# Expert tiles of a mixture-of-experts layer: 64 tiles of two blocks and 7 of one block in place of 71 of two

### What is the reference?

```python
x = x + attention(xn) + moe(xn)            # xn = layernorm(x), x is (8, 1024, 256)
# moe: 8192 tokens, 8 experts, 2 chosen per token, D = 256, FF = 1024
logits = xf @ router_w.T                   # softmax, top 2, weights normalised
capacity = int(1.25 * N * K / E) + 1       # 2561 rows at most per expert
h = silu(einsum('ech,ehf->ecf', buf, w1))  # buf: each expert's rows, in order
out_buf = einsum('ecf,efh->ech', h, w2)
combined = sum over the 2 choices of out_buf[expert, slot] * k_prob   # then + xn
```

### Which lines change?

- The loop keeps 71 tiles, but tiles 0 to 63 (PT) have two blocks and tiles 64 to 70 have one. `blocks(t)`, `done(t)` and `ring(t)` give the number of blocks of a tile and the semaphore values that follow from it. All tile code uses `blocks(t)`: one gather, one transpose, one y_scale, one add per block; hidden matmuls with 128 moving columns instead of 256 in tiles of one block (still 48 of them); 24 instead of 48 matmuls in `expert_out`; silu and the split over 256 columns instead of 512.
- The table now lists first each expert's pairs of full or partly filled blocks, expert by expert, and then the odd block of each expert that has one. With these inputs there are 64 pairs and 4 odd blocks, so tiles 64 to 67 hold the odd blocks and tiles 68 to 70 have nothing.
- The table is computed with one partition per tile (a column of tile numbers against 16 entries), in 27 operations over 1 to 256 elements in place of 17 over 8 to 568; 12 of the 27 don't wait for their result. Two PE transposes (`table_turn`, in the tail before the last product of the first half of the attention, "ab3") turn the two columns into a row in PSUM, as a new member "tab" of the ring of banks, and `table_read` on DVE copies them to `tab`, after the drains of "ab0" to "ab2". The waits for `tab_ready` become waits for that read.
- `iota_i` has 32 columns instead of 256.

```diff
-MT = (N * TOPK + E * (TS - 1)) // TS
+PT = N * TOPK // TS
+MT = (N * TOPK + E * (P - 1)) // P - PT
+def blocks(t):
+    return 2 if t < PT else 1
+def done(t):
+    return sum(blocks(k) for k in range(t))
+def ring(t):
+    return 16 * sum(blocks(k) for k in range(t % XR, t + 1, XR))
...
+TAIL = [w for u in ATTN for w in (attn("tab") if u[1] == "ab3" else []) + [u]]
...
 def rows_turn(sp, t):
-            sp.wait_ge(rows_in[t % XR], (t // XR + 1) * 32)
+            sp.wait_ge(rows_in[t % XR], ring(t))
...
-            for a in range(2):
+            for a in range(blocks(t)):
...
+        def table_turn(pe, phase, b):
+            dst = small_ap(phase, "attn", "tab", b, pe)
+            pe.wait_ge(tab_found, 1)
+            for k in range(2):
+                mm = nc.tensor.transpose(dst[0:1, k * P:(k + 1) * P], tab_col[:, k:k + 1], ident32[:, :])
+            mm.then_inc(attn_filled, 1)
...
             q_features(pe, b, 1, 0)
+            if not body:
+                table_turn(pe, phase, b)
             attend(pe, phase, b, HT - 1)
...
+            n = blocks(t) * P
...
-                                big[j][:, i2 * TS:(i2 + 1) * TS],
+                                big[j][:, i2 * n:(i2 + 1) * n],
                                 we[:, bass.ds(e * EXPERT + (k * 2048 + wl * 1024 + c * P), P)],
-                                moe_xT[t % XT][:, xl * KC + k, :], ...
+                                moe_xT[t % XT][:, xl * KC + k, 0:n], ...
...
 def expert_out(pe, t, u, first):
-            for a in range(2):
+            for a in range(blocks(t)):
...
 def add_out(t, u):
-                hold(pool, my_read, t * 2 + 2)
-                for a in range(2):
+                hold(pool, my_read, done(t + 1))
+                for a in range(blocks(t)):
...
             for t in range(HT - 1):
                 attend_drain(dve, phase, b, t)
+            if not body:
+                table_read(dve, phase, b)
             constant_part(dve, b, 1)
...
+        def table_read(dve, phase, b):
+            src = drain(dve, phase, "attn", "tab", b)[0:1, 0:2 * P].rearrange("p (k t) -> p k t", k=2)
+            v.tensor_copy(tab[:, :, :], src[:, :, 0:MT]).then_inc(attn_read, 1)
```

More of the change, by code:

```diff
@@ L68 @@
 PREP = [u for u in BODY if u[0] == "prep"]
[L69 to L72, removed]
+ATTN = [u for u in BODY if u[0] == "attn"]
+TAIL = [w for u in ATTN for w in (attn("tab") if u[1] == "ab3" else []) + [u]]
+PER = {"prep": len(PREP), "attn": len(ATTN)}
 SMALL_BANKS = 3
@@ L82, in reader, with uses, same @@
     return "act" if name in ACT_READS else "dve"
+def uses(part, b):
+    return PREP if part == "prep" else TAIL if b == B - 1 else ATTN
 def reads(use, b):
-    same = [u for u in (PREP if use[0] == "prep" else TAIL) if reader(u[1]) == reader(use[1])]
-    return b * len(same) + same.index(use) + 1
+    def same(part):
+        return [u for u in part if reader(u[1]) == reader(use[1])]
+    return b * len(same(PREP if use[0] == "prep" else ATTN)) + same(uses(use[0], b)).index(use) + 1
 SEQ = ([(u[0], u[1], 0) for u in PREP]
@@ L1462, in tile_table @@
+            size, upto, used, start, step = take(G), take(G, G), take(G), take(G + 1), take(G)
+            col, pairs, place_, past, hits = take(1), take(1), take(1), take(2, G), take(2)
+            wrap = take(1)
             dve.wait_ge(vsum_ready, B)
             dve.wait_ge(vp_ready, 2 * B)
[L1464 to L1466 removed]
@@ L1467, in tile_table @@
[L1467 to L1472, removed]
@@ new lines, in tile_table @@
+            ch.step(v.tensor_scalar(col, tok_f[:, 0:1], -float(N), None, ALU.add))
+            ch.link(v.tensor_copy(iota_f, iota_i[:, :]))
+            ch.step(v.tensor_scalar(start[:, 0:E], iota_f[:, 0:E], float(RROWS), None, ALU.mult))
+            ch.step(v.tensor_tensor(upto, down(iota_f[:, 0:G], G), across(iota_f[:, 0:G], G), ALU.is_le))
+            ch.link(v.tensor_scalar(edge, iota_f[:, 0:K], float(TS), None, ALU.mult))
+            ch.link(v.tensor_tensor(over, across(cnt, K), down(edge, G), ALU.is_gt))
@@ new lines, in tile_table @@
+            ch.link(v.tensor_reduce(found, over, AX.X, ALU.add))
+            ch.step(v.tensor_tensor(size[:, E:G], found[:, E:G], found[:, 0:E], ALU.subtract))
+            ch.step(v.scalar_tensor_tensor(start[:, E:G], found[:, 0:E], float(TS), start[:, 0:E], ALU.mult, ALU.add))
+            ch.step(v.memset(start[:, G:G + 1], float(TRASH)))
+            ch.link(v.tensor_scalar(size[:, 0:E], found[:, 0:E], 2.0, None, ALU.mult))
+            ch.link(v.tensor_tensor(upto, upto, down(size, G), ALU.mult))
@@ new lines, in tile_table @@
+            ch.link(v.tensor_reduce(used, upto, AX.X, ALU.add))
+            ch.step(v.tensor_scalar(pairs, used[:, E - 1:E], 0.5, float(PT), ALU.mult, ALU.min))
+            ch.link(v.scalar_tensor_tensor(start[:, 1:], used, -float(P), start[:, 1:], ALU.mult, ALU.add))
+            ch.step(v.tensor_tensor(step, start[:, 1:], start[:, 0:G], ALU.subtract))
+            ch.link(v.scalar_tensor_tensor(place_, pairs, col, col, ALU.min, ALU.add))
+            ch.link(v.tensor_scalar(past[:, 0, :], used, place_, None, ALU.is_le))
```

80 lines of the change are left out of this document (45 added, 35 removed).

### Where does the old version spend its time?

One profiled execution on the slowest core, in us unless ns is written; L12 is line 12 of the kernel. 1 busy time (PEld: TensorE's weight loads), 2 busy tenths in 40 slices (PEclk: granted clock), 3 DMA queues, 4 the chain that ended last, 5 costly groups with the idle time before them and its releaser, 6 DMA issues.

```text
span 1386.2 us, 38134 instructions
## 1 busy us (share of the span) xinstructions
PE 1202.6 (87%) x14334; PEld 976.1 (70%) x14334; DVE 839.0 (61%) x1942; ACT 627.9 (45%) x1108; POOL 715.1 (52%) x660
## 2 busy tenths in 40 slices
PE   4678787878787878439899999999999999999997
PEld 2545464646454546228788888888888888888886
DVE  6789988999998886834344344344344444434432
ACT  4567776777776767323232332333233233233222
POOL 3327272727272727442555555555555555555553
PEclk9889987999998978569999999999999999999998
DMA  4105050606050406079644444444444444444451
GB/s 148 47 33 184 32 184 32 185 32 184 33 184 32 154 32 215 2 226 284 187 78 78 74 72 79 76 69 79 76 73 77 76 77 75 73 74 76 78 73 16
DMA packets 156139, 133.73 MB, mean 96 GB/s; under 512 B 93825, under 2 KB 144258, under 8 KB 154946
## 3 DMA queue, kind: packets, MB, share of 16 engines
q1 hardware_dynamic: 122338, 95.58, 24.2%
q0 software_dynamic: 33632, 35.71, 16.3%
HBM read 61.83 MB, written 52.61 MB: 83 GB/s over the span
## 4 chain that ended last, share of the span: by engine, by line
PE 70%; DVE 18%; issue 5%; ACT 4%; DMA 1%; POOL 1%; SPq 0%; DVEq 0%; ACTq 0%; POOLq 0%
PE bank L953 27%; PE bank L969 26%; DVE area L1342 4%; PE bank L777 3%; PE bank L805 3%; PE bank L836 3%; DVE area L1244 2%; PE bank L822 2%; PE bank L862 2%; PE bank L741 1%; PE bank L716 1%; DVE area L1367 1%; DVE area L1374 1%; DVE area L1236 1%; DVE area L1333 1%
## 5 line engine op out<-in xcount | busy, mean ns | idle before, releaser
L953 PE MATMUL bank<-area 128*128 128x256 f16 x3408 | 388.6, 275 | 21.0 <-DMA area<-xg 17.1
L1488 DVE TENSOR_SCALAR area<-area 128x512 f16<-128x512 f32 x284 | 128.5, 452 | 425.1 <-ACT area L642 421.8
L969 PE MATMUL bank<-area 128*128 x3408 | 383.5, 273 | 0.0
L953 PEld LDWEIGHTS bank<-area 128*128 x3408 | 335.6, 99 | 62.8 <-issue 21.8
L969 PEld LDWEIGHTS bank<-area 128*128 128x128 f16 x3408 | 333.3, 98 | 38.7
L1146 POOL DMA_INDIRECT out_dram<-area,mt x142 | 228.8, 1611 | 236.2 <-ACT area L652 209.7
L1062 POOL DMA_INDIRECT slot_table<-area x128 | 147.4, 1151 | 215.3 <-DVE dump_f L1321 174.4
L642 ACT ACTIVATE area<-bank 128x512 f32<-128x512 f32 x284 | 169.5, 597 | 191.7 <-PE bank L953 191.2
L652 ACT ACTIVATE area<-bank,mt 128x256 f32<-128x256 f32 x142 | 59.5, 470 | 329.5 <-PE bank L969 329.5
L1490 DVE SCALAR_TENSOR_TENSOR area<-area 128x512 f16<-128x512 f32 x284 | 196.7, 693 | 9.8
L1139 POOL DMA_INDIRECT xg<-xn_split,mt x142 | 143.0, 1007 | 45.8 <-issue 42.7
(11 more groups left out here) (177 smaller groups left out, 1371.6 us busy)
## 6 DMA issues: line engine op xcount, KB each, us to landing
area<-in_w_dram SPq DMA_DIRECT2D x32, 512.0 KB, 6.0
experts_split<-area SPq DMA_DIRECT2D x32, 512.0 KB, 4.1
area<-experts_split SPq DMA_DIRECT2D x8, 2048.0 KB, 8.0
area<-in_x_dram SPq DMA_DIRECT2D x16, 512.0 KB, 7.1
xn_split<-area SPq DMA_DIRECT2D x16, 512.0 KB, 2.9
out_dram<-area SPq DMA_DIRECT2D x32, 256.0 KB, 5.1
xg<-xn_split,mt POOLq DMA_INDIRECT x142, 2.9
area<-xg SPq DMA_TRANSPOSE x142
```

The costliest lines, as they stand in the source:

```text
L953: mm = nc.tensor.matmul(big[j][:, i2 * TS:(i2 + 1) * TS], we[:, bass.ds(e * EXPERT + (k * 2048 + wl * 1024 + c * P), P)], moe_xT[t % XT][: ...
L969: mm = nc.tensor.matmul(yb[:, a * D:(a + 1) * D], hT[u % 2][:, c, hl, a * P:(a + 1) * P], we[:, bass.ds(e * EXPERT + off, D)], start=(c == ...
L1488: v.tensor_scalar(hT[u % 2][:, 2 * j:2 * j + 2, 0, :], h32[j], H_SCALE, None, ALU.mult).then_inc(mh_step, 1)
```

### How long did it take before?

| | us |
|---|---|
| three runs | 1385.09, 1393.39, 1381.79 |
| their median | 1385.09 |
| the profiled execution, whole | 1387.81 |
| its span, first to last instruction | 1386.2 |

### What was predicted before the run?

TensorE's matmuls bound the last stage before; in one-block tiles its sequencer would. Savings of 18.5 (tiles), 2.2 (end) and 0.5 (table), less 1.0 (clock), make 20.2 us: 1385.1 falls to 1365.0 us, range 1349 to 1377.

### What happened to the run time?

The kernel now needs 1.5% less time.

The changed kernel took 1366.4 us (median of four runs, 1364.4 to 1367.6) beside 1385.3 for the kernel before, 18.9 less. The ratio is 0.9854, with an interval of 0.9809 to 0.9899: faster by 1.5%. The forecast was 1365.0. Run again with five rounds it gave 0.9858 (0.9834 to 0.9882). The profiled execution after has a span of 1366.0 us, 20.2 less than before.

A forecast was written before the change was run, and what follows sets the result against it.

The forecast's parts named there:

- The sequencer's pace: One-block tiles: TensorE's sequencer, with register operations 132 ns apart and two value loads, needs 8.2 us a tile; chance 0.65.
- the simple halving: One-block tiles: the view not taken, that matmuls alone set the cost, 5.3 us a tile, half of before.
- matmuls alone: One-block tiles: rival that the sequencer's pace is hidden and only matmuls count, 1350 us in all; chance 0.09.
- the weight loads: Hidden of one-block tiles: rival that 98 ns weight loads set the pace, hidden 4.7 us, total 1360.3; chance 0.04.
- The sum for tiles 64 to 70: From hidden(64)'s start to the last expert_out's end: 60.1 us against 78.6 before, saving 18.5.
- The end: Behind the last matmul: one scaling and one add instead of two, 7.0 us against 9.2, saving 2.2.
- the adds of tile 69 have landed by then: Behind the last matmul: the last add has no wait for the previous tile's adds, starting 0.76 us after the scaling.
- The table: DVE's path between place and the last batch's drains: 5.1 us instead of 6.1, with table_read 0.5 saved net.
- The clock: TensorE in one-block tiles, busy 65%: full clock mostly, some dips, 1 us lost, with 0 and 12 as ends.
- a falling clock: One-block tiles: rival that TensorE falls to 1.2 GHz, 10.2 us a tile, 1377 in all; chance 0.17.
- POOL: One-block tiles: POOL's chain of add, landing and table load takes 5.9 us a tile, under 8.2, costing nothing.
- The signs: Profile after: tiles 8.2 us apart, "issue" in the chain, PE busy some 35 us less, span ending 7 us after matmuls.

The follow-up runs named there:

- fixed_small_loads: Changed kernel with one-block tiles' matmuls at expert 0's fixed address, no register operations there, value loads kept: 1354.1 us, ratio 0.9754 to the kernel before.
- fixed_small: Changed kernel with one-block tiles' matmuls at expert 0's fixed address and TensorE's value loads there left out too: 1354.7 us, ratio 0.9758 to the kernel before.

### Why was the prediction right?

- **The sequencer's pace.** The choice against the simple halving was the step that mattered. Forecast 8.2 us a tile, measured 8.0. Of the rivals, "matmuls alone" (0.09) came true only in `fixed_small_loads` and `fixed_small`, once the register operations were gone, and there for two tiles until POOL was late; and the weight loads (0.04) didn't hold the pace even there: the Trainium skill's 81 ns a pair ("TensorE: Matmul & The Clock Gate", "Back-to-back issue gap") stands against 56 measured in `fixed_small`. That it was the sequencer's instructions is shown in both directions, by the register operations taken out in whole and in part and by the value loads halved and doubled.
- **The sum for tiles 64 to 70.** Forecast 60.1 us, measured 59.1. Sized by 32 x 0.138 for hidden, where the row of the small tile gives 0.129: that the 4.4 us of the full tile held stops for a filled queue is likely, but no run tests it. The other row, with room in the queue, 0.132, was the better one.
- **The end.** Forecast 7.0, measured 8.0. The term at fault is the 4.1 us behind the last add, taken over from the kernel before: it measured 5.1, with 0.7 of the difference in POOL's closing DRAIN. The step "the adds of tile 69 have landed by then" failed too, but cost 0.1 us.
- **The table.** Forecast 0.5 saved net, measured 0.4.
- **The clock.** Forecast 1 us lost, measured none: 1.00 in all stretches of the small tiles. One outcome doesn't tell whether the chance of 0.17 on a falling clock was too high: with doubled loads, and TensorE idle for longer in each 9.4 us tile, expert_out(69) did meet a clock of 0.50. In the changed kernel, with a gap of 0.7 to 0.8 us in each tile, TensorE kept 2.4 GHz. By the section "A second HAM failure mode: psum-queue depth-cycling" of the same page of the Trainium skill such gaps can make the clock go back and forth; over these seven tiles they didn't.
- **POOL.** 5.9 us worked out for its chain; 5.8 to 6.1 measured once it was next in line.
- **The total.** The tiles, the end and the table give 19.5 + 1.2 + 0.4 = 21.1 us, and the stretch ahead of hidden(64), which came out 1.0 longer than the table's saving lets expect, took one back: 20.2 between the two profiled executions. So the agreement with the forecast's 20.2 owes something to chance, since errors of up to 1.0 us in the parts cancelled; by the medians the saving was 18.9 and the time 1.4 us over the forecast.
- **The signs.** Three of the signs I named were wrong: the end, as said above; PE's busy time fell by 23 us and not 35, as listed latencies cover the gaps; and the chain showed DVE's split rather than only "issue".

### What carries over to other kernels?

Before halving the work of an instruction, ask what feeds it: count the instructions on the engine's own sequencer per tile, registers and value loads included, and compare their time with the smaller work; rows of register operations at a fixed distance while the queue has room are the sign. A releaser that the chain names is a guess by time; look at the waiting instruction itself, and if it stood for 51 ns, look elsewhere. Compare kernels part by part where a stage that is not changed wanders by more than the effect, and look behind the last matmul too, down to the sequencers' last instructions, since an order that is good for the loop can cost nearly as much at the end.

### What did the runs show of the hardware that was not expected?

- Register operations on TensorE's sequencer kept their distance, 128 to 134 ns on the average of a hidden of 128 columns at clock 1.00, and 132 in one of 256 columns at clock 0.50. In the changed kernel's last tiles most stand 124 ns apart and about every eighth 150 to 305. They are listed at 46 ns each, so the listed duration is about a third of the cost.
- In full tiles their removal was worth 0.3 us in 56 tiles, in small tiles 12.9 us in seven.
- POOL's closing DRAIN took 2.6 us in the kernel before, 3.2 in the changed kernel and 6.0 to 6.1 where the small tiles were spread over the loop, though it started 2.9 us behind the start of the last add in all of them.
- TensorE kept its full clock, 1.00, over seven small tiles in which its matmuls would have needed 5.3 of 8.0 us.
